# Sorted expert tiles of a decoder's last MoE layer: down weights streamed per tile, deeper gathers, routing by group of batches

## The edit

- The down weights of each tile are loaded by SyncE into four rotating buffers (`wo_now`), in front of the up weights of the same tile and on the same queue. From tile 4 on, both loads wait for the up matmuls and for the down matmuls of tile i-4. TensorE reads the rotating buffer and loads no register value. The resident down weights stay, for the folded bias alone.
- Gathers run ten tiles ahead instead of six.
- The ranks are worked out by group of batches (`choose`, `weigh`): groups 0 and 1 together, then 2, then 3.
- TensorE does the counting matmuls before the 64 matmuls that fold the bias, not after them; matmuls whose result nobody reads (`unread`) are put in at three places.
- The pairs are numbered by token (token * 2 + k), so that the two results of a token lie next to each other in DRAM; the normalized rows are stored twice to match, and the read back at the end is one load per group instead of two.
- The token list is written first, with a signal of its own.

```diff
@@ -45,7 +45,7 @@
 NT = 2 * N // P + E - 1
-AHEAD = 6
+AHEAD = 10
 UNUSED = 2 * N
@@ -154,6 +154,7 @@
         wi = R[:, 0, :, :].rearrange("p s (w n) -> p (s w) n", w=2)
+        wo_now = R[:, 3, :, :].rearrange("p s (w n) -> p (s w) n", w=2)
 
@@ -180,14 +181,14 @@
             ("bc_up", "w_upper", 1), ("bc_rem", "diag_ready", HI), ("sp_log", "omega_sp", 1),
-            ("t_mm", "l_mm", HI * NG), ("cnt_mm", "vt_mm", NG), ("lst_mm", "vv_mm", NG), ("bt_mm", "dots_mm", 2 * NG), ("ebo_mm", "hk_mm", NG),
+            ("t_mm", "l_mm", HI * NG), ("cnt_mm", "vt_mm", NG), ("lst_mm", "vv_mm", NG), ("bt_mm", "dots_mm", 2 * NG), ("wd_in0", "w_win", 16), ("wd_in1", "w_ctx", 16 * 6), ("wd_in2", "w_gate", 16 * 6), ("wd_in3", "w_lru", 16 * (6 + E)), ("ebo_mm", "hk_mm", NG),
             ("xt_ev", "l_ev", HI * NG), ("bt_ev", "lam_done", HI * NG), ("ebo_ev", "v2_ev", HI * NG),
...
             ("y_in0", "w_e0a", 48 * ((E + 2) // 2)), ("y_in1", "w_e0b", 48 * ((E + 1) // 2)),
-            ("y_in2", "cw_even", 48), ("y_in3", "cw_odd", 48), ("out_sent", "w_att", 16 * (6 + NG)), ("moe_const", "hc_pool", NG * len(POOL_HC)),
+            ("y_in2", "cw_even", 48), ("y_in3", "cw_odd", 48), ("out_sent", "w_att", 16 * (6 + 2 * NG)), ("moe_const", "hc_pool", NG * len(POOL_HC)),
         ):
@@ -261,7 +262,7 @@
         bias_at = flatG[0:E * M1, 1, 512:512 + NT * M1].rearrange("p (a m) -> p a m", m=M1)
-        is_bias = flatG[0:E * M1, 1, 1024:1024 + NT * M1]
+        is_bias = flatG[0:E * M1, 2, 7 * GT:7 * GT + NT * M1]
         x_at = lambda i: (flatG[:, 1, i * P:(i + 1) * P] if i < 32 else flatG[:, 2, (i - 32) * P:(i - 31) * P])
@@ -269,8 +270,8 @@
         h_at = lambda i: flatG[:, 2, (4 + i % 3) * GT:(5 + i % 3) * GT]
-        y_in = lambda g: flatG[:, 1, g * 2 * GT:(g + 1) * 2 * GT].rearrange("p (k b d) -> p k b d", k=2, b=GB)
-        xn_dram = nc.dram_tensor("xn_rows", (N, D), F32).ap()
+        y_in = lambda g: flatG[:, 1, g * 2 * GT:(g + 1) * 2 * GT].rearrange("p (b k d) -> p b k d", k=2, b=GB)
+        xn_dram = nc.dram_tensor("xn_rows", (2 * N, D), F32).ap()
         y_dram = nc.dram_tensor("y_rows", (2 * N + NT * P, D), F32).ap()
@@ -402,7 +403,8 @@
                 sp.wait_ge(S["ln_xn_b"], 5 * NG + g + 1)
-                sp.dma_start(xn_dram.rearrange("(b t) d -> t b d", t=T)[:, gb(g), :], xn[:, gb(g), :]).then_inc(S["xn_out"], 16)
+                for k in range(2):
+                    sp.dma_start(xn_dram.rearrange("(t b k) d -> t b k d", t=T, k=2)[:, gb(g), k, :], xn[:, gb(g), :]).then_inc(S["xn_out"], 16)
 
@@ -415,11 +417,17 @@
                     sp.wait_ge(S["up1_mm"], i - 3)
+                if i == 3:
+                    wait(sp, "ebo_mm", 1)
+                if i >= 4:
+                    sp.wait_ge(S["down1"], i - 3)
+                sp.dma_start(wo_now[:, i % 4, :].rearrange("p (m n) -> p m n", m=M1),
+                             a["exp_wo"][bass.ds(e, 1), :, :].rearrange("e (m p) n -> (e p) m n", p=P)).then_inc(S[f"wd_in{i % 4}"], 16)
                 sp.dma_start(wi[:, i % 4, :], a["exp_wi"][bass.ds(e, 1), :, :].rearrange("e p n -> (e p) n")).then_inc(S[f"wi_in{i % 4}"], 16)
...
             for g in range(NG):
-                for k in range(2):
-                    sp.dma_start(y_in(g)[:, k], y_dram[k * N:(k + 1) * N].rearrange("(b t) d -> t b d", t=T)[:, gb(g), :]).then_inc(S[f"y_in{g}"], 16)
+                sp.dma_start(y_in(g).rearrange("p b k d -> p b (k d)"),
+                             y_dram[0:2 * N].rearrange("(t b k) d -> t b (k d)", t=T, k=2)[:, gb(g), :]).then_inc(S[f"y_in{g}"], 16)
             for g in range(NG):
@@ -514,8 +522,9 @@
                     split_w2(e)
-            for ap, step_by, base, per_partition in ((iota, 1, 0, 0), (tile_at, P, 0, 0), (pair_id, P, 1, 1), (unused_at, P, UNUSED + 1, 1), (part_id, 0, 0, 1)):
+            for ap, step_by, base, per_partition in ((iota, 1, 0, 0), (tile_at, P, 0, 0), (unused_at, P, UNUSED + 1, 1), (part_id, 0, 0, 1)):
                 gp.iota(ap[:], pattern=[[step_by, ap.shape[1]]], base=base, channel_multiplier=per_partition, allow_small_or_imprecise_dtypes=True)
+            gp.iota(pair_id[:], pattern=[[1, 2], [2, B]], base=1, channel_multiplier=2 * B, allow_small_or_imprecise_dtypes=True)
             gp.memset(zeros[:], 0.0)
@@ -637,11 +646,12 @@
 
-            wait(pool, "xn_out", 16 * NG)
+            wait(pool, "xn_out", 32 * NG)
             wait(pool, "lst_rdy", 1)
...
             wait(pool, "y_zero", 16)
+            wait(pool, "lst_rdy", 2)
             for i in range(NT):
@@ -1563,6 +1573,32 @@
 
+            def choose(g0, g1):
+                bs, nb_ = slice(g0 * GB, g1 * GB), (g1 - g0) * GB
+                rank, chosen = router[:, 2, bs], router[:, 3, bs]
+                dve.wait_ge(S["gl_read"], g1)
+                for e in range(1, E):
+                    ins = v.tensor_tensor(pair[:, 0, bs, e, 0:e], le[:, bs, 0:e], le[:, bs, e:e + 1].broadcast_to([P, nb_, e]), ALU.is_equal)
+                step(ins)
+                step(v.tensor_reduce(rank, pair[:, 0, bs], AX.X, ALU.add))
+                for k in range(2):
+                    step(v.tensor_tensor(chosen, top[:, bs, k:k + 1].broadcast_to([P, nb_, E]), le[:, bs], ALU.is_gt))
+                    step(v.tensor_tensor(rank, rank, chosen, ALU.add))
+                v.tensor_scalar(chosen, rank, 1.5, None, ALU.is_lt).then_inc(S["sel_rdy"], 1)
+                step(v.tensor_scalar(choice[:, 0, bs], rank, 0.5, None, ALU.is_lt))
+                wait(dve, "sel_rdy", 1 if g0 == 0 else g1 - 1)
+                step(v.tensor_tensor(choice[:, 1, bs], chosen, choice[:, 0, bs], ALU.subtract))
+
+            def weigh(g0, g1):
+                bs, nb_ = slice(g0 * GB, g1 * GB), (g1 - g0) * GB
+                v.tensor_tensor(router[:, 4, bs], router[:, 3, bs], le[:, bs], ALU.mult)
+                step(v.tensor_tensor(small[:, 3, bs], top[:, bs, 0], top[:, bs, 1], ALU.add))
+                step(v.reciprocal(small[:, 1, bs], small[:, 3, bs]))
+                v.tensor_tensor(cw1[:, bs], router[:, 4, bs], small[:, 1, bs].unsqueeze(2).broadcast_to([P, nb_, E]), ALU.mult).then_inc(S["gl_cw"], 1)
+                v.tensor_reduce(per_pair[:, 0].rearrange("p (k b) -> p k b", k=2)[:, :, bs], choice[:, :, bs], AX.X, ALU.add)
+                step(v.tensor_tensor(per_pair[:, 3].rearrange("p (k b) -> p k b", k=2)[:, :, bs], top[:, bs, 0:2].rearrange("p b k -> p k b"),
+                                     small[:, 1, bs].unsqueeze(1).broadcast_to([P, 2, nb_]), ALU.mult))
+
             ln_lower(5, 0)
@@ -1586,33 +1622,20 @@
             gate_logits(1)
-            gate_top(1)
+            step(gate_top(1))
+            choose(0, 2)
             gate_hidden(3, 0)
             gate_hidden(3, 1)
+            weigh(0, 2)
             gate_logits(2)
-            gate_top(2)
+            step(gate_top(2))
+            choose(2, 3)
+            weigh(2, 3)
             gate_logits(3)
             step(gate_top(3))
-            for e in range(1, E):
-                ins = v.tensor_tensor(pair[:, 0, :, e, 0:e], le[:, :, 0:e], le[:, :, e:e + 1].broadcast_to([P, B, e]), ALU.is_equal)
-            step(ins)
-            step(v.tensor_reduce(router[:, 2], pair[:, 0], AX.X, ALU.add))
-            for k in range(2):
-                step(v.tensor_tensor(router[:, 3], top[:, :, k:k + 1].broadcast_to([P, B, E]), le, ALU.is_gt))
-                step(v.tensor_tensor(router[:, 2], router[:, 2], router[:, 3], ALU.add))
-            rank, chosen = router[:, 2], router[:, 3]
+            choose(3, 4)
+            weigh(3, 4)
             lo_w, b_of, a_of, w_of = (per_pair[:, k] for k in range(4))
-            v.tensor_scalar(chosen, rank, 1.5, None, ALU.is_lt).then_inc(S["sel_rdy"], 1)
-            step(v.tensor_scalar(choice[:, 0], rank, 0.5, None, ALU.is_lt))
-            wait(dve, "sel_rdy", 1)
-            step(v.tensor_tensor(choice[:, 1], chosen, choice[:, 0], ALU.subtract))
-            v.tensor_tensor(router[:, 4], chosen, le, ALU.mult)
-            step(v.tensor_tensor(small[:, 3, :], top[:, :, 0], top[:, :, 1], ALU.add))
-            step(v.reciprocal(small[:, 1, :], small[:, 3, :]))
-            v.tensor_tensor(cw1[:], router[:, 4], small[:, 1, :].unsqueeze(2).broadcast_to([P, B, E]), ALU.mult).then_inc(S["gl_cw"], 1)
-            v.tensor_reduce(lo_w.rearrange("p (k b) -> p k b", k=2), choice[:], AX.X, ALU.add)
-            step(v.tensor_tensor(w_of.rearrange("p (k b) -> p k b", k=2), top[:, :, 0:2].rearrange("p b k -> p k b"),
-                                 small[:, 1, :].unsqueeze(1).broadcast_to([P, 2, B]), ALU.mult))
             v.tensor_tensor(vw[:, :, 0], lo_w, pair_id[:], ALU.mult)
@@ -1652,16 +1675,14 @@
             listed = bank(1)[:, 0, 0:NT]
-            v.tensor_scalar(per_tile[:, 2], listed, 2048.5, -2048.0, ALU.is_ge, ALU.mult)
+            v.tensor_scalar(token[:], listed, -1.0, 0.0, ALU.add, ALU.max).then_inc(S["lst_rdy"], 1)
```

(31 more changed lines are left out.)

## What the kernel has to compute

```python
xf = layernorm(x).reshape(2048, 128)                       # N = 2048 tokens
logits = selu(xf @ gate_wi + gate_bi) @ gate_wo + gate_bo  # one logit for each of the 8 experts
topv, topi = top_k(logits, 2)
topv = topv / topv.sum(-1)
w = scatter of topv to (2048, 8)
h = selu(einsum('nh,ehf->enf', xf, exp_wi) + exp_bi)       # exp_wi 8 x 128 x 512
out_e = einsum('enf,efh->enh', h, exp_wo) + exp_bo         # exp_wo 8 x 512 x 128
x = x + einsum('enh,ne->nh', out_e, w)
```

## The kernel as it stood

| | before |
|---|---|
| time, median of 3 runs | 967.0 us (966.14 to 972.32) |
| the profiled execution's own time | 966.37 us |
| its span | 964.6 us |
| TensorE busy | 809.5 us (84%) |
| VectorE busy | 764.7 us (79%) |
| ScalarE busy | 502.6 us (52%) |
| GpSimd busy | 490.6 us (51%) |
| DMA moved | 38.62 MB, mean 40 GB/s |

### One profiled run, no edit

How to read it: one execution, slowest core, us unless ns; L and a number is a source line. 1 busy time by engine, 2 the same in 40 slices (tenths; PEclk the granted TensorE clock), 3 DMA queues, 4 the chain that set the end, 5 groups by cost and what they waited for, 6 DMA issues and landing times.

```text
span 964.6 us, 14504 instructions
## 1 busy us (share of the span) xinstructions
PE 809.5 (84%) x4965; PEld 579.5 (60%) x4965; DVE 764.7 (79%) x1379; ACT 502.6 (52%) x921; POOL 490.6 (51%) x490
## 2 busy tenths in 40 slices
PE   8958777777798999999998777898988996688882
PEld 7433232222367888888665655686766785677672
DVE  6589999999978589998489978869989768355454
ACT  5966666676557455553554222256666740244441
POOL 6359999999932113131188524546433100466662
PEclk9969999999999999999999799999999996699987
DMA  7000000000000033123000000000000210555555
GB/s 202 1 0 1 0 1 0 0 1 0 0 2 1 16 107 121 61 77 88 1 1 1 0 1 1 1 1 2 2 14 13 65 47 12 106 125 138 124 121 148
DMA packets 38275, 38.62 MB, mean 40 GB/s; under 512 B 5131, under 2 KB 30745, under 8 KB 37434
## 3 DMA queue, kind: packets, MB, share of 16 engines
q1 hardware_dynamic: 35706, 32.57, 11.4%
q0 software_dynamic: 2496, 5.12, 3.1%
HBM read 30.86 MB, written 6.82 MB: 39 GB/s over the span
## 4 chain that ended last, share of the span: by engine, by line
PE 42%; DVE 18%; ACT 5%; issue 5%; DMA 3%; POOL 2%; SPq 0%; DVEq 0%; ACTq 0%; POOLq 0%; another core or an unknown queue 0%
PE ps L1729 10%; PE ps L1903 4%; PE ps L2242 3%; PE ps L2251 3%; PE ps L1722 3%; DMA G<-xn_rows,token 2%; PE ps L1977 2%; PE ps L2110 2%; PE ps L1777 2%; DVE small L1509 2%; PE ps L2220 1%; PE ps L2100 1%; PE ps L2056 1%; DVE R L1470 1%; DVE G L1512 1%
## 5 line engine op out<-in xcount | busy, mean ns | idle before, releaser
L1729 PE MATMUL ps<-xhl,whl 128*128 128x512 f32 x576 | 143.9, 399 | 5.3 <-ACT G L697 2.6
L1729 PEld LDWEIGHTS ps<-xhl,whl 128*128 128x128 f32 x576 | 108.2, 192 | 29.8 <-issue 5.6
L474 POOL TENSOR_TENSOR R<-G,R 128x1024 f32<-128x1024 f32 x43 | 100.9, 2360 | 27.7 <-ACT R L703 21.3
L1178 DVE TENSOR_TENSOR_SCAN R<-ps,R 128x1024 f32<-128x1024 f32 x43 | 97.5, 2278 | 5.5 <-POOL R L483 5.5
L745 ACT ACTIVATE ps<-G,negAb,negA 128x508 f32<-128x508 f32 x128 | 95.0, 779 | 2.6 <-DVE R L1178 2.6
L1756 PE MATMUL ps<-bc,sel 96*128 96x512 bf16 x128 | 47.2, 396 | 51.5 <-ACT LN L710 22.1
L1777 PE MATMUL ps<-R,ident 128*128 128x512 f32 x172 | 82.2, 600 | 0.0
L1756 PEld LDWEIGHTS ps<-bc,sel 96*128 96x128 bf16 x128 | 12.5, 99 | 104.6 <-ACT LN L710 35.8
L703 ACT COPY R<-ps 128x512 f32<-128x512 f32 x64 | 37.5, 586 | 70.2 <-PE ps L1756 70.2
L817 ACT ACTIVATE G<-ps 128x512 f32<-128x512 f32 x72 | 42.8, 599 | 56.0 <-PE ps L1729 54.1
L632 POOL DMA_INDIRECT G<-xn_rows,token x39 | 38.6, 990 | 63.4 <-DVE per_tile L1661 51.8
(11 more groups left out here) (377 smaller groups left out, 2132.6 us busy)
## 6 DMA issues: line engine op xcount, KB each, us to landing
R<-in_exp_wi_dram SPq DMA_DIRECT2D x39, 256.0 KB
G<-cw_by_expert SPq DMA_DIRECT2D x6, 1024.0 KB, 5.0
ew<-in_w_dram SPq DMA_DIRECT2D x24, 128.0 KB, 2.2
y_rows<-zeros SPq DMA_DIRECT2D x1, 2048.0 KB, 9.2
G<-in_exp_wo_dram SPq DMA_DIRECT2D x8, 256.0 KB, 4.6
G<-y_rows SPq DMA_DIRECT2D x8, 256.0 KB, 4.8
X<-in_x_dram SPq DMA_DIRECT2D x4, 256.0 KB
xn_rows<-LN SPq DMA_DIRECT2D x4, 256.0 KB
```

Of the source, the lines that this page charges most:

```text
L474: gp.tensor_tensor(halves(dBu[i % 3]), duT[:, :, gcols(i // NS)], Bsb[:, i % 4:i % 4 + 1, :].broadcast_to([P, HI, GT]), ALU.mult).then_inc ...
L1178: v.tensor_tensor_scan(hst[i % 3], bank(2 * j, 2).rearrange("p h n -> p (h n)"), dBu[i % 3], 0.0, ALU.mult, ALU.add).then_inc(S["scanned"], 1)
L1729: ins = mm(mix(out) if n == N_WIN1 else out, whl[:, wslot(n), i, m * P:(m + 1) * P], rhs, start=k == 0, stop=k == 2)
```

## Timing with the edit

Change in run time: +1.3%.

| | before | after |
|---|---|---|
| time, median of 10 runs | 968.97 us (966.14 to 973.8) | 981.68 us (978.65 to 985.5) |
| ratio, 95% interval | | 1.0128 [1.0101, 1.0156] |
| the profiled execution's own time, span | 966.37 us, 964.6 us | 975.37 us, 973.4 us |
| TensorE busy | 809.5 us | 807.4 us |
| DMA moved | 38.62 MB | 49.88 MB |

The change makes the kernel slower by 1.3%, 12.7 us between the medians.

The account below looks back on a forecast made before the run. The prediction held no engine full in the tile loop and took late-released weight loads to set its pace, 3.3 us per tile. 967 us, less 12 saved, plus 9.5 in the loop, gave about 964 us, range 942 to 985.

Parts of the forecast that it names:

- The mechanism of the loop: Tile loop: up load waits for down matmuls of tile i-4, two steps later, behind a second 256 KB; one step remains.
- steady term: Tile loop: landing 4.8 us plus an up and a down batch of 0.89 each, over two steps: 3.3 us per tile.
- the 0.85 that was forecast: Tile loop: the added bytes raise the DMA share from 0.51 to about 0.85.
- four free tiles: Start of the tile loop: four tiles not held back, about 2.6 us each, in a loop of 126 us.
- the 12 us saved: Mostly ahead of the loop: list matmuls 7 us, ranks 0 to 1, loop start up to 3, token list and final loads 2.
- The list matmuls at full clock: Ahead of the loop: 64 list matmuls fall from 13.93 to about 7 us, with bias matmuls and fillers in the gap.
- a warm start of the loop: Loop start, at a granted clock of 0.69 before, gains up to 3 us.
- an earlier token list and a shorter end: Ahead of and behind the loop: earlier token list and fewer final loads save 2 us together.
- The removal of the waits for gathered rows: Tile loop: ten gathers ahead take the waits for gathered rows out of the loop; no separate size given.
- The estimate for the pair: Tile loop: both 256 KB loads land in 4.8 us, the same as one load queued with others.
- -12 + 9.5: Whole kernel: 12 us saved, loop 9 to 10 us longer; 967 becomes about 964 us. Within 1%: chance 0.32.
- The way to slower that the prediction named: Tile loop: pair lands after 6 us under contention, 3.9 us per tile, loop 147, whole 985 us; slower: chance 0.30.

## Looking back

### Why the prediction was wrong

**The cause of the slower time.** After the change both weight loads of tile i wait for the down matmuls of tile i-4, with one step left before the up weights are needed, where the up load had waited for the up matmuls, two steps earlier, and TensorE stands idle until they land. Two comparisons and the trace show it. With the streaming kept, bytes and packets the same, and the up loads released early again, the kernel took 963.3 us instead of 981.7. With the down weights resident and the up loads released late, it took 971.2 us instead of 962.4. In the trace of after the up load's last recorded landing event comes 0.09 to 0.29 us ahead of the up matmuls in all 35 tiles that are held back. The order of the two loads sets a part of the cost: with both late but the up weights issued first, the kernel took 974.4 us. So, in ratio to the kernel before: streaming without late release 0.9933, resident 0.9935, late release alone 1.0020, late with both loads 1.0048 or 1.0128 by their order. The late release costs about 8 us by itself and 11 to 19 us with a second load beside it; the doubled weight traffic without it costs nothing that could be measured.

**The mechanism of the loop was right, and its steady term was well sized in the trace.** The prediction said that only one step remains for two loads, put the time from the down matmuls to the up matmuls at 4.8 us and a tile at 3.3 us. The trace has a median of 4.81 us, and 3.33 us per tile from the sixth tile on. That trace is of an execution 6 us faster than the median, so a typical one may lose more per tile. The DMA share rose to 0.75 from 860 to 880 us, not to the 0.85 that was forecast.

**The step that failed first: the start of the loop.** The prediction counted four free tiles at 2.6 us and the rest at 3.3, 126 us in all. The loop took 132.0 us in the trace. Its first five tiles took 17.8 us (825.41 to 843.18), where the forecast has 13.7 (4 x 2.6 + 3.3) and the kernel before took 11.2; that is about 4 of the 6 us, the rest is in the 33 tiles behind them and the last one. The four free tiles were not the loss, their up matmuls start 2.07 us apart (825.41 to 831.63). The first loads that are held back come late: the up matmuls of the fifth tile start 6.9 us, those of the sixth 9.6 us (833.58 to 843.18) after their release, not 4.8, each 0.09 us behind the last recorded landing event of its up load, and TensorE idles for 4.4 us. The traces point to the burst of gathers, though no run changed the number of gathers with the streaming kept: the first packet of the fifth tile's loads starts 2.6 us after its issue, where the median over the loop is 1.0 us, and from 828 us to that packet the DMA engines carry gathers only, in packets of 1.3 us each. The eight loads before (two megabytes) can't be it, all their packets had started by 828 us. Nor is a slow start special to late loads: with the down weights resident and early loads, ten gathers ahead, the first five tiles took 17.9 us too, and with six gathers ahead 11.2.

**The second failed step: the 12 us saved.** The list matmuls at full clock saved what was said, 13.93 - 7.12 = 6.8 us, but only 5.0 us of it are left where the loop begins: the rows of the second tile land in 5.91 us after their issue, not 3.42. Then 3 us more were booked for a warm start of the loop and 2 us for an earlier token list and a shorter end (1.6 measured for the end). With the streaming undone, all other parts gained 6 us, not 12. The warm start was not there in after: TensorE idled for 2.26 us for those rows, was granted a clock of 0.52 from 825 to 828 us, and its first up matmuls took 1.92 us, the fourth tile's 1.06. With the down weights resident the start was warm and gave nothing back: that kernel's first up matmuls begin 7.0 us earlier than before and its sixth tile's 0.3 us earlier. There TensorE was at the 2.4 GHz level when the loop began, then idled with the vector engine, which stood still for 5.6 us behind the first tile, and was granted 0.74 on average from 820 to 840 us, so part of it at the 1.2 GHz level again. The vector engine waited for the signal of the second tile's up matmuls, which came at 832.34 us where TensorE's records of them end at 825.48; why is open. Six gathers ahead instead of ten, with resident weights, shortened the first five tiles from 17.9 to 11.2 us and left the time the same in ratio (0.9929 and 0.9935). The removal of the waits for gathered rows was also no gain: with resident weights a tile takes 3.05 us with ten gathers ahead, as the 3.06 of before with six. No kernel kept up 2.6 us a tile over the loop; even the fastest one takes 2.90 us from the sixth tile on.

**A third miss, in the composition of the landing time: the 4.8 us were right partly by luck.** The estimate for the pair came from a 256 KB load that lands in 4.8 us in a queue of eight, as if two loads cost no more than one in a queue. In after the 4.8 us are 0.2 us until SyncE issues the down load, 0.5 more until it issues the up load, and 4.13 (median) from there to the up matmuls. A late up load without a second one needs 2.99 us from its issue, or less, as some of its up matmuls wait for other engines; with the down load behind it instead of in front it is 3.89, and with the down load in fewer, larger packets 4.01. So the time does not go with the bytes alone: counted from the first issue, the pair takes 4.6 us, 1.5 times as long for twice the bytes. The Trainium skill states ("DMA: Bandwidth & Descriptors", section "Anatomy of one DMA — SWDGE (gpsimd) path") that about 2.0 us of every transfer are fixed and do not scale with its size; the fit there is for GpSimd's path, and these loads go through SyncE's. The traces agree in the direction, with 2.99 us for one load and 4.6 for two; they don't separate the fixed part from the contention with gathers and scatters. The same page ("Specifications") puts the smallest transfer at full rate at 512 B; the traces agree, as rows of 2 KB in place of 512 B left the time from the down matmuls to the up matmuls at 4.88 us.

**The size of the whole.** Forecast: -12 + 9.5, 964 us, no change. Measured by ratios: -6 for all other parts and +19 for the streaming, 12 to 13 us more. The traces show 8.8 us: 15.4 more in the loop, 5.0 and 1.6 saved before and behind it. The way to slower that the prediction named, 985 us by a pair that lands after 6 us under contention, is not what happened either: the pair landed in 4.8 us.

### What to carry to other kernels

When a load is moved behind another wait, count the steps between its release and its use and compare them with the time from wait to landing, for the first tiles too: here a release two steps later cost 8 to 9 us with the same bytes, and twice the bytes released in time cost nothing that could be measured. If two loads have buffers that come free at different times, give each its own wait and issue them at the step where both are free (here the up weights of tile i beside the down weights of tile i-2), not both at the later one. Time the first tiles of a loop apart from the rest: what was gained ahead of the loop can be given back in them, as here (7.0 us earlier at the first tile and 0.3 at the sixth). When a profile names no releaser, look at the signal that the instruction waits for, and when it came.

### What the hardware showed that was not expected

- One 256 KB load was usable 2.99 us (median) after its issue at a DMA share of about 0.48 (the window below, of the kernel with resident weights and late loads), and 4.13 us after it with a second load of 256 KB at a share of 0.75. SyncE issued it 0.55 us (median, up to 3.19) after the end of TensorE's records of the matmuls that it waited for.

```profile
860.00:880.00 20.00, 15.04 (x106) 13.72 (x106) 10.46 (x20) 8.58 (x18) 10.96 (x12) 0.91 0.48 114
```

- From 827 to 833 us of after the DMA engines were busy at 0.99 and 0.72 while they moved 62 and 37 GB/s. The windows of 3 us:

```profile
827.00:830.00 3.00, 2.43 (x15) 2.19 (x15) 1.71 (x3) 1.68 (x4) 1.64 (x2) 0.75 0.99 62
830.00:833.00 3.00, 3.00 (x30) 3.00 (x29) 2.11 (x5) 2.50 (x6) 1.89 (x2) 1.00 0.72 37
```

A share near 1 is thus no proof of bytes moved; in the loop 0.73 stood for 209 GB/s (up weights released early). From 828 us on only the packets of GpSimd's queue were left, and one of 4 KB took 1.3 us on average, where a 2 KB packet of the up weights took 0.08 to 0.09 us.

- TensorE's signals can come long after the end of its records: 6.9 us for the second tile's up matmuls with resident weights (825.48 and 832.34 us), 2.3 us for the first transpose with six gathers ahead (823.64 and 825.90). The engines that waited went on 0.02 to 0.03 us after the signal.
